# The bias of the masked attention's values: one-row matmuls, and ScalarE takes the values out of PSUM

## The diff under test

For each batch and each half of its bank, a matmul of one row (ones times the bias row) now opens the accumulation group, which puts the bias into PSUM: four more matmuls with 256 columns in f32. The ten instructions that take the values out become plain copies on ScalarE, placed between its copies of the turned input for the first and the second pair; VectorE's ten instructions, and their place after the second hidden step of the second pair, are gone. The semaphores `v_mm` and `v_ev` count as before.

```diff
--- before.py
+++ after.py
@@ -456,12 +456,14 @@
                 last.then_inc(k_mm, 1)
             def values_projection(b):
 
+                mm(bank(6 + b, D), ones_sb[0:1, :], bv1row[0:1, :], start=True, stop=False)
                 for k in range(DC):
-                    mm(bank(6 + b, D), ctx_sb[:, k, b * NK:b * NK + KA], wv1_sb[:, k, :], start=(k == 0),
+                    mm(bank(6 + b, D), ctx_sb[:, k, b * NK:b * NK + KA], wv1_sb[:, k, :], start=False,
                        stop=(k == DC - 1))
+                mm(ps[:, 6 + b, D:2 * D], ones_sb[0:1, :], bv1row[0:1, :], start=True, stop=False)
                 for k in range(DC):
                     last = mm(ps[:, 6 + b, D:2 * D], ctxr[:, b, k, :, :].rearrange("p h q -> p (h q)"), wv1_sb[:, k, :],
-                              start=(k == 0), stop=(k == DC - 1))
+                              start=False, stop=(k == DC - 1))
                 last.then_inc(v_mm, 1)
 
             def spread_max(n, at):
@@ -795,12 +797,28 @@
             for blk in range(0, NBLK, 2):
                 xb = xn1[:, TPB * blk:TPB * (blk + 1), :]
                 nc.scalar.activation(xb, xb, ACT.Copy, bias=RN, scale=sc[:, 3:4]).then_inc(b_rn, 1)
+            def values_cache():
+
+                act.wait_ge(k_zero, 6 + HG)
+                for b in range(B):
+                    act.wait_ge(v_mm, b + 1)
+                    nc.scalar.copy(vhead[:, b, :, 0:HD], ps[:, 6 + b, 0:D].rearrange("p (h d) -> p h d", d=HD)
+                                   ).then_inc(v_ev, 1)
+                    for j in range(HG):
+                        q = slice(QD * j, QD * (j + 1))
+                        nc.scalar.copy(
+                            vpack[q, b, :, j, 0:HD].rearrange("p (g u) d -> p g u d", u=2),
+                            ps[q, 6 + b, D:2 * D].rearrange("p (g t u d) -> p g t u d", t=HG, u=2, d=HD)[:, :, j]
+                        ).then_inc(v_ev, 1)
+
             for pair in range(NBLK // 2):
                 for h in range(2):
                     blk = 2 * pair + h
                     act.wait_ge(b_T, blk + 1)
                     nc.scalar.copy(xqT[:, :, TB * blk:TB * (blk + 1)],
                                    ps[:, 5 * h, :].bitcast(BF16).rearrange("p (c t) -> p c t", c=DC)).then_inc(b_xqT, 1)
+                if pair == 0:
+                    values_cache()
                 if pair == 1:
 
                     act.wait_ge(w_T, 2)
@@ -1185,27 +1203,9 @@
                     ps[:, 1 + 2 * (m % 2):3 + 2 * (m % 2), :].rearrange("p h t -> p (h t)"), b1i[:, m:m + 1],
                     -1.0e38, ALU.add, ALU.max, accum_out=hmx[:, m, pair:pair + 1]).then_inc(b_h, 1)
 
-            def values_cache():
-
-                dve.wait_ge(k_zero, 6 + HG)
-                for b in range(B):
-                    dve.wait_ge(v_mm, b + 1)
-                    nc.vector.tensor_tensor(
-                        vhead[:, b, :, 0:HD], ps[:, 6 + b, 0:D].rearrange("p (h d) -> p h d", d=HD),
-                        bv1row[:].rearrange("p (h d) -> p h d", d=HD), ALU.add).then_inc(v_ev, 1)
-                    for j in range(HG):
-                        q = slice(QD * j, QD * (j + 1))
-                        nc.vector.tensor_tensor(
-                            vpack[q, b, :, j, 0:HD].rearrange("p (g u) d -> p g u d", u=2),
-                            ps[q, 6 + b, D:2 * D].rearrange("p (g t u d) -> p g t u d", t=HG, u=2, d=HD)[:, :, j],
-                            bv1row[q].rearrange("p (g t u d) -> p g t u d", t=HG, u=2, d=HD)[:, :, j], ALU.add
-                        ).then_inc(v_ev, 1)
-
             for pair in range(NBLK // 2):
                 for m in range(FC):
                     hidden_max(pair, m)
-                    if pair == 1 and m == 1:
-                        values_cache()
 
             dve.wait_ge(b_h, done(b_h, FC * NBLK // 2))
             link(nc.vector.tensor_reduce(hm8[:], hmx[:], AX_X, ALU.max))
```

## The program it belongs to

```python
x = x + _L0_xattn_ref(_layernorm(x), ctx, ...)
x = x + _L0_ffn_ref(_layernorm(x), ...)     # quantised: needs max over all of h
x = x + _L1_xattn_ref(_layernorm(x), ctx, ctx, mask, ...)
x = x + _L1_ffn_ref(_layernorm(x), ...)

# in _L1_xattn_ref
v = (value @ wv.T + bv).reshape(B, Tk, HEADS, HEAD_DIM).transpose(0, 2, 1, 3)
...
out = jnp.einsum('bhqk,bhkd->bhqd', attn, v)

# in _L0_ffn_ref: quant_linear quantises h by jnp.max(x) over the whole tensor
h = jax.nn.relu(quant_linear(x, w1, b1))
return quant_linear(h, w2, b2)
```

## The kernel as it stood

| what | value |
|---|---|
| time, median of 3 (lowest to highest) | 340.71 us (340.1 to 341.59) |
| the profiled execution: its time, and its span | 342.7 us, 340.3 us |
| busy over the span: PE, DVE, ACT, POOL | 297.7, 219.9, 174.5, 96.4 us |
| granted clock of PE (1.00 is 2.4 GHz) from 60 to 65 us, and from 70 to 96 us | 0.50, 1.00 |
| the 16 hidden steps on DVE, first start and last end | 72.12 us, 94.79 us |
| DVE's ten value instructions inside that stretch | 84.78 us to 87.42 us |
| busy from 80 to 85 us: PE, DVE, ACT | 4.18, 5.00, 0.00 us |

### One profiled run, no edit

How to read it: one execution, slowest core, us unless ns; L and a number is a source line. 1 busy time by engine, 2 the same in 40 slices (tenths; PEclk the granted TensorE clock), 3 DMA queues, 4 the chain that set the end, 5 groups by cost and what they waited for, 6 DMA issues and landing times. The chain is left out here.

```text
span 340.3 us, 5332 instructions
## 1 busy us (share of the span) xinstructions
PE 297.7 (87%) x1536; PEld 187.9 (55%) x1538; DVE 219.9 (65%) x512; ACT 174.5 (51%) x328; POOL 96.4 (28%) x139
## 2 busy tenths in 40 slices
PE   4799996868749899889999989996897899999994
PEld 2486664632226577334564545453551687787883
DVE  1779879899988975876666692669855424131315
ACT  1387755621259911683568363745154557555230
POOL 2654967920002444052245220009301001000000
PEclk9979999699969697797999996999599999999999
DMA  7999400000000000000000000000000000010103
GB/s 230 387 284 267 155 1 2 0 0 2 0 2 0 0 2 0 0 0 2 1 0 3 0 2 0 0 2 0 0 0 2 1 0 2 0 63 0 64 0 123
DMA packets 11569, 13.57 MB, mean 40 GB/s; under 512 B 2228, under 2 KB 10548, under 8 KB 11316
## 3 DMA queue, kind: packets, MB, share of 16 engines
q1 hardware_dynamic: 11548, 13.31, 12.5%
HBM read 11.21 MB, written 2.10 MB: 39 GB/s over the span
## 5 line engine op out<-in xcount | busy, mean ns | idle before, releaser
L1275 DVE SCALAR_TENSOR_TENSOR big<-big,mask 128x1024 f32<-128x1024 f32 x40 | 60.6, 1522 | 6.6 <-ACT big L845 6.5
L845 ACT ACTIVATE big<-ps,shift_c 128x1024 f32<-128x1024 f32 x40 | 44.3, 1114 | 15.8 <-PE ps L594 9.5
L313 POOL TENSOR_TENSOR rstd<-ve,mhalf 128x4 f32<-128x4 f32 (+1 forms) x16 | 17.2, 1076 | 118.9 <-DVE ve L307 118.9
L899 ACT ACTIVATE big<-ps,b1e 128x512 fp8e4<-128x512 f32 x32 | 21.9, 686 | 28.7 <-PE ps L689 28.7
L689 PE MATMUL ps<-big_r,w1eh 128*128 128x512 f32 x128 | 36.0, 403 | 0.6 <-DVE big_r L1337 0.6
L594 PE MATMUL ps<-qhl,kha 32*128 32x512 f32 x128 | 28.7, 456 | 0.9 <-ACT big L845 0.6
L689 PEld LDWEIGHTS ps<-big_r,w1eh 128*128 128x128 f32 x128 | 23.2, 188 | 5.3 <-issue 0.8
L851 ACT COPY big<-ps 128x512 f32<-128x512 f32 x16 | 9.4, 587 | 32.4 <-PE ps L609 32.4
L549 PE MATMUL ps<-w2qT,r 128*128 128x256 bf16 x128 | 21.4, 324 | 3.8 <-DVE r L1230 2.7
L332 PE MATMUL ps<-idf,stage 128*128 128x128 f32 x96 | 19.0, 296 | 4.1 <-DVE xnTl L1261 2.2
L606 PE MATMUL ps<-big,vpack 128*128 128x512 f32 x32 | 20.1, 715 | 2.3 <-DVE big L1275 2.3
(11 more groups left out here) (175 smaller groups left out, 610.6 us busy)
## 6 DMA issues: line engine op xcount, KB each, us to landing
x_sb<-x SPq DMA_DIRECT2D x4, 512.0 KB, 6.4
big<-w SPq DMA_DIRECT2D x2, 1024.0 KB, 9.1
out<-r SPq DMA_DIRECT2D x4, 512.0 KB, 2.9
big<-maskT SPq DMA_DIRECT2D x1, 1024.0 KB
big<-w_1T SPq DMA_DIRECT2D x1, 1024.0 KB, 17.3
w1e_sb<-w_1T SPq DMA_DIRECT2D x1, 1024.0 KB, 5.9
big<-maskT SPq DMA_DIRECT2D x4, 208.0 KB
wq_sb<-wq1T SPq DMA_DIRECT2D x1, 512.0 KB, 5.0
```

What stands on the lines that cost most here:

```text
L845: nc.scalar.activation(exps[:, u], ps[:, 2 * (u % 2):2 * (u % 2) + 2, :], ACT.Exp, scale=HD ** -0.5, bias=shift_c[:]).then_inc(t_exp, 1)
L899: nc.scalar.activation(h8[:, blk % 2, m, :], ps[:, 2 + m % 4, :], ACT.Relu, bias=b1e[:, m:m + 1], saturate=False).then_inc(f_h8, 1)
L1275: nc.vector.scalar_tensor_tensor(out=exps[:, u], in0=exps[:, u], scalar=CAP, in1=mask[:, k, bass.ds(TB * blk, TB)].unsqueeze(1).broadcast_ ...
```

## Measured

New time over old: 1.0235, so slower.

The changed kernel took 349.29 us (median of 4, 348.87 to 349.84), the kernel before 341.15 us (median of 4): the ratio is 1.0235, 95% interval 1.0196 to 1.0275. I had forecast no measurable change, 340.5 us. The profiled execution after has a span of 347.9 us, against 340.3 us before.

What follows compares the result with a forecast made beforehand. The prediction took VectorE's 16 hidden steps, between 72.1 and 94.8 us, to bound the kernel. Extra TensorE work of 2.0 us less a 2.2 us gain made -0.2 us, so 340.5 us, range 339.0 to 342.3 us.

Steps and rivals of the forecast that it cites:

- VectorE's row would lose 2.67 us and get back a gap of 0.46 us: VectorE's row of 16 hidden steps: ten value instructions leave, TensorE's turns of the second weights leave a gap; gain 2.2 us.
- TensorE's extra work would reach VectorE: Before VectorE's first hidden step at 72.12 us: slack under 0.1 us, so 2.0 of 2.1 us extra reach VectorE.
- four one-row matmuls cost as much as four full ones of 256 columns: TensorE's value matmuls: row number counted as no help, eight instructions, 2 x 1.03 = 2.1 us at full clock.
- the clock was 0.50 at the start of the values but has risen before their end, so the extra work falls on the full clock: TensorE's value matmuls: the added bias matmuls were priced at full clock, 2.1 us, of which 2.0 us reach VectorE.
- The way to slower that I named: Extra value matmuls keep the half clock: 4.1 us added, kernel 342.6 us; chance of slower by over 0.5% 0.16.
- ScalarE's ten copies cost nothing: ScalarE's ten value copies fall into 5.55 us of waiting; at VectorE's 2.67 us, even twice that, they fit.
- the sum, which I had as 2.0 - 2.2 = -0.2 us: Whole change: 2.0 us added ahead of VectorE's row less 2.2 us gained in it; no measurable change, chance 0.7.

## Afterwards

### Why the prediction was wrong

The main cause of the slowdown of 8.1 us (349.29 against 341.15 us) is TensorE's clock. The change put four matmuls of one row (the bias) between the full matmuls of the values, at a moment when the clock was at its low level. Before, the full matmuls raised it at 66 us; with the one-row ones among them it stayed at 0.50 until 83 us, so that not only the added work but all the value matmuls, the turns of the input behind them and the first hidden steps ran at half speed, right on the path to VectorE's 16 hidden steps. The number that shows it: with the same four bias matmuls in the same places, but over all 128 rows, the kernel took 342.66 us, and the stretch from the first value matmul to the end of VectorE's row took 31.81 us in place of 38.59 us. With the one-row matmuls put behind all the full ones it took 343.00 us. That is 2.5 and 2.9 us above the kernel before on the same chip (340.15 us).

What it is about one-row matmuls between full ones that keeps the clock low is open. They use one row of 128, and at each change of the number of rows the weights are no longer loaded ahead; the run with 128 rows removes both. The second also costs time by itself: at the low clock, a bias matmul with its full ones took 3.15 us, and 2.72 us with 128 rows, an estimated 1.7 us over all four.

Point by point:

- That VectorE's row would lose 2.67 us and get back a gap of 0.46 us, a gain of 2.2 us: right. With the copies moved to ScalarE alone (and no bias) the row took 20.54 us against 22.67 us, 2.13 us less, and the gap of 0.47 us was there.
- That TensorE's extra work would reach VectorE, since the slack ahead of its first hidden step is under 0.1 us: right. In the changed kernel VectorE waited 8.72 us for TensorE there.
- That four one-row matmuls cost as much as four full ones of 256 columns, 2.1 us at full clock: right where the clock was up. Behind the full ones they took 1.93 us. The Trainium skill, on its page "TensorE: Matmul & The Clock Gate", section "Why this matters for your kernels", states that a matmul over 32 rows takes the same time as one over 128; for one row the trace agrees where the clock was high and matmuls of one row followed each other, with 0.43 us from start to start (69.56 to 69.99 us) as for a bias matmul over 128 rows (67.98 to 68.41 us).
- That "the clock was 0.50 at the start of the values but has risen before their end, so the extra work falls on the full clock": this is the step that failed. I took the moment of the rise, 66 us, as given, whatever TensorE runs. The runs showed that the rise depends on what runs: the clock stayed at 0.50 through the stretch from 65 to 75 us, in which TensorE shows as busy all the time, and rose only at about 83 us; with the bias matmuls over 128 rows it rose shortly after 67 us. The Trainium skill, on its page "TensorE: Matmul & The Clock Gate", section "Part 1: The HAM clock gate", says that "activity releases the throttle". Read as busy time in the profile, that rule would have the clock rise here as before, and the measurement decides against that reading.
- The way to slower that I named, that the extra matmuls keep the half clock, for 342.6 us: the right mechanism, much too small. I put the half clock on the eight added instructions alone. In the trace the values took 12.47 us against 4.95 us, 7.52 us more: the four one-row matmuls took 1.14 to 1.15 us each, 4.6 us, and the full ones, which stayed at the half clock too, 7.9 us in place of 4.95 us. Behind them the turns and the first hidden matmuls lost another 1.15 us up to VectorE's start.
- That ScalarE's ten copies cost nothing: right. They began at 78.85 us in the changed kernel, behind the copies of the turned input, and with them alone the stretch was 1.91 us shorter than before.

So the sum, which I had as 2.0 - 2.2 = -0.2 us, comes out near that size where the clock rises in time: with 128 rows the stretch is 0.14 us longer than before, and with the one-row matmuls behind the full ones 0.56 us. The totals are 2.5 and 2.9 us above before, though, and that part is not settled. With 128 rows, in the profiled execution, the low clock of the next layer, which in the kernel before had ended by 104 us, lasted to 105 us, and the attention's first masked step came 1.4 us later than before. The ten executions spread over 4.5 us (339.16 to 343.61). The median of the mean granted clock over the whole kernel was 0.933 with 128 rows and 0.931 with the one-row matmuls last, against 0.947 before, which points at the clock of the later stages; why it was lower there is open, and no run isolated it.

### What to carry to other kernels

Before small matmuls with few rows are put into a chain on TensorE, look at the granted clock there: if it is low at that point and the next full matmuls are to raise it, put the few-row ones behind them, or give them all rows. Look further down the trace too, as that does not make them safe: in this kernel before the change, the clock fell behind four one-row matmuls that began at 128.08 us at the high clock, with TensorE never idle. That row was there to be read before the prediction, and it says that a busy TensorE does not hold the clock by itself. When you price a change in a stretch where the clock is about to rise, do not take the moment of the rise as given; ask what everything behind it costs if it does not come. A bias of one row cost as much time as a full matmul with the same columns (0.43 us at the high clock), so it is cheap only where TensorE has slack.

### What the runs showed of the hardware that was not expected

- TensorE showed busy for 10 of 10 us (65 to 75 us) at a granted clock of 0.50 while one-row matmuls stood between the full ones; the same sequence over 128 rows was at 1.00 from 70 us on.
- At a change between matmuls of one row and of 128, the weights were not loaded ahead: the load began 0.65 us after the one before it at the low clock, and 0.33 us after it at the high clock. Between matmuls that all had 128 rows they were loaded ahead (load at 63.80 us, matmul at 64.22 us).
- Four one-row matmuls in a row at the high clock, 1.93 us of them, left it high where they stood behind the full value matmuls (0.96 from 67 to 70 us, 1.00 from 70 to 75 us). Four others, 1.99 us from 128.08 us on in the kernel before, were followed by a fall between 130 and 131 us, without idle time of TensorE.
- In the kernel with the one-row matmuls alone the clock was still at 1.00 until 62 us (0.87 from 62 to 63 us, 0.50 from there), and fell while TensorE waited 1.48 us for its values, which began at 63.59 us; it then stayed low for 20 us, as in the changed kernel.
